# Perceiver block, stages A and B: order of exponentials, film matmuls, key steps and loads

### What is the reference?

```python
# A: cross attention onto the context (16 x 1601 x 192), 4 heads, top 32 of 1601 keys
scores = einsum(Q, K) / sqrt(32)
probs  = softmax(top_k(scores, 32))            # scattered back, zeros elsewhere
c_t    = einsum(mean_over_heads(attn), x_vision @ Wv) * text_mask
# B: film, state-space convolution, film, feed-forward
x = layernorm(x_text, g_norm_in, b_norm_in)
scale_in, shift_in = split(c_t @ W_film_in + b_film_in)
x = x * (1 + gate * scale_in) + gate * shift_in
y = irfft(rfft(x) * rfft(K_ssm))[:L] + x * D_skip   # K_ssm from powers of exp(dt * A)
scale_out, shift_out = split(c_t @ W_film_out + b_film_out)
y = y * (1 + gate * scale_out) + gate * shift_out
xt = x_text + y
xt = xt + gelu(layernorm(xt) @ W1 + b1) @ W2 + b2
return layernorm(xt, g_norm_out, b_norm_out)
# then: C attention with rope, D experts (top 2 of 8), E attention of 16 heads onto the
# whole context, F attention with memory keys and a top 64, G feed-forward
```

### What does the change do?

In stage A, ScalarE takes the last exponentials of a unit before the key copies that wait for TensorE; `row_scale` comes one round of the top 32 earlier; the context values are made for each batch on its own, batch 0's ahead of `kernel_dft`; key step 13 moves from stage A to stage B. GpSimd scales both rows of film biases by the gate and adds 1 to the scale halves, and TensorE lays them into PSUM (banks 1 and 3) before the last `mean`. In stage B both films follow each other, VectorE reads the first one from PSUM, and the gate is applied in the copy of the context values. Three value steps ahead of the feed-forward's turn become one behind it, and four at the stage's end become six. SyncE loads the weights of stage C and of the feed-forward ahead of the stacking of batch 0, which now follows the last gather. Several semaphores become one counter, `made`, with named values; the hunks that only rename such waits are left out here.

```diff
@@ -387,7 +388,7 @@
         KEY_BANK = (4, 6, 7, 4, 6, 7, 4, 6, 7, 6, 7, 6, 7, 7, 4, 5)
-        LOWS_APART, KEYS_IN_A = (12, 13), 14
+        LOWS_APART = (12,)
...
@@ -398,9 +399,9 @@
                 o = PS[:, KEY_BANK[n], 0:js.stop - js.start]
                 if n == 0:
                     pe.wait_ge(S["wk1_in"], 16)
-                    pe.wait_ge(S["ident16"], 1)
+                    pe.wait_ge(S["made"], MADE["minus16"])
                     pe.wait_ge(S["scores_sb"], 2)
-                if n < KEYS_IN_A and KEY_BANK[n] in KEY_BANK[:n]:
+                if KEY_BANK[n] in KEY_BANK[:n]:
 
                     pe.wait_ge(S["kv_lo"], n - KEY_BANK[:n][::-1].index(KEY_BANK[n]))
                 pe.wait_ge(S[f"ctxT{b}_in"], 32)
...
@@ -479,12 +480,13 @@
             act.wait_ge(S["kfreq_psum"], n + 1)
             cp(kfreq[:, n * P:(n + 1) * P], PS[:, 2 * n, 0:P]).then_inc(S["kfreq"], 1)
         SCORE_BANK = (0, 4, 0, 0)
+        FILM_BANK = (1, 3)
         WARM = 14
         LAST_CUT = 8 * P
 
         def pe_A(pe, mm, mm2):
 
-            pe.wait_ge(S["ones_set"], 1)
+            pe.wait_ge(S["made"], MADE["ones"])
             def stay_warm(n):
 
                 for _ in range(n):
...
@@ -592,6 +594,25 @@
                             coefT[:, n * 8 + k].rearrange("p b d -> p (b d)"),
                             bigT[:, n * 8 + k].rearrange("p a d -> p (a d)"), start=True, stop=True)
                 i_.then_inc(S["lag_psum"], 1)
+
+            def context_values(b):
+
+                bs = slice(b * T, (b + 1) * T)
+                if b == 0:
+                    pe.wait_ge(S["kv_lo"], 13)
+                    pe.wait_ge(S["wB_in"], 16 * 3)
+                pe.wait_ge(S["cx_out"], b + 1)
+                for o in range(2):
+                    os_, at = slice(o * P, (o + 1) * P), o * P + b * T
+                    mm(PS[:, 7, at:at + T], wB["wv0"][:, 0, os_], CX[:, 0, bs], start=True, stop=False)
+                    i_ = mm(PS[:, 7, at:at + T], wB["wv0"][0:CD1, 1, os_], CX[0:CD1, 1, bs], start=False, stop=True)
+                i_.then_inc(S["B_ct_psum"], 1)
+
+            def film_rows(f):
+
+                pe.wait_ge(S["made"], MADE["film_rows"])
+                pe.wait_ge(S["lag_raw"], 2)
+                mm(PS[:, FILM_BANK[f], :], ones[0:1, :], row_of[("film_in", "film_out")[f]], start=True, stop=False)
 
             score(0)
             score(1)
...
@@ -615,23 +636,25 @@
             pe_key(pe, mm, 12)
             pe_key_low(pe, mm, 12)
             gather(0)
+            gathered_turn(0)
             turn_powers(2)
             turn_powers(3)
-            gathered_turn(0)
             mean(2)
             lag_products(0)
             lag_products(1)
-            pe_key(pe, mm, 13)
+            context_values(0)
             kernel_dft(pe, mm, 0)
-            pe_key_low(pe, mm, 13)
             kernel_dft(pe, mm, 1)
+            for f in range(2):
+                film_rows(f)
             mean(3)
             gather(1)
             gathered_turn(1)
+            context_values(1)
 
         def act_A(act):
 
-            act.wait_ge(S["ones_set"], 1)
+            act.wait_ge(S["made"], MADE["ones"])
             nc.scalar.activation(small[:, 60:61], ones[:, 0:1], ACT.Sin)
             act.wait_ge(S["mask_in"], 16)
             nc.scalar.activation(maskrow, masku8, ACT.Identity, bias=minus_big[32:32 + B, :], scale=BIG,
...
@@ -729,18 +752,16 @@
             act_key(act, 11)
             powers_turned(1)
             act_key(act, 12)
+            exps_rest(2)
             act_key_low(act, 12)
-            exps_rest(2)
             gather_out(0)
+            cx_out(0)
             exps_all(3)
             powers_turned(2)
             powers_turned(3)
-            cx_out(0)
             lag_out(0)
             lag_out(1)
-            act_key(act, 13)
             exps_rest(3)
-            act_key_low(act, 13)
             kfreq_out(act, 0)
             kfreq_out(act, 1)
             mean_out(1)
...
@@ -827,7 +848,7 @@
                     elif i < KTOP // 8 - 1:
                         own.step(last)
                     src = rest[q]
-                    if i == 1 and r >= 1:
+                    if i == 0 and r >= 1:
                         row_scale(r - 1)
                 last.then_inc(S["topk"], 1)
...
@@ -944,6 +965,10 @@
             cmul(part(coef, 4, 4), part(coef, 0, 4), spread(wp[2], 4), 4)
             pool.drain().then_inc(S["powers"], 1)
             prob(1)
+            pool.wait_ge(S["wB_in"], 16 * 3)
+            films = rows[0:1, 0:1024].rearrange("p (f a d) -> p f a d", f=2, a=2)
+            g.tensor_scalar(films[:, :, 0, :], films[:, :, 0, :], gate[0:1, :], 1.0, ALU.mult, ALU.add)
+            g.tensor_scalar(films[:, :, 1, :], films[:, :, 1, :], gate[0:1, :], None, ALU.mult).then_inc(S["made"], 1)
             cmul(part(big, 2), part(big, 1), part(big, 1))
             cmul(part(big, 3), part(big, 2), part(big, 1))
             cmul(part(big, 4), part(big, 2), part(big, 2))
...
@@ -979,44 +1004,30 @@
         def pe_B(pe, mm, mm2):
 
-            pe.wait_ge(S["cx_out"], B)
-            pe.wait_ge(S["kfreq"], 1)
-            pe.wait_ge(S["wB_in"], 16 * 3)
-            for o in range(2):
-                os_ = slice(o * P, (o + 1) * P)
-                mm(PS[:, 0, os_], wB["wv0"][:, 0, os_], CX[:, 0, :], start=True, stop=False)
-                i_ = mm(PS[:, 0, os_], wB["wv0"][0:CD1, 1, os_], CX[0:CD1, 1, :], start=False, stop=True)
-            i_.then_inc(S["B_ct_psum"], 1)
-            def film(f):
-
-                o = PS[:, 1 + f, :]
-                if f:
-                    pe.wait_ge(S["kfreq"], 2)
-                mm(o, ones[0:1, :], row_of[("film_in", "film_out")[f]], start=True, stop=False)
-                if f == 0:
-                    pe.wait_ge(S["B_ct"], 1)
-                mm(o, ctT[:, 0, :], wB["film"][:, f, 0, :], start=False, stop=False)
-                mm(o, ctT[:, 1, :], wB["film"][:, f, 1, :], start=False, stop=True).then_inc(S["B_film_psum"], 1)
-
-            film(0)
+            pe.wait_ge(S["B_ct"], 1)
+            for f in range(2):
+                for k in range(2):
+                    i_ = mm(PS[:, FILM_BANK[f], :], ctT[:, k, :], wB["film"][:, f, k, :], start=False, stop=k == 1)
+                i_.then_inc(S["B_film_psum"], 1)
+            pe.wait_ge(S["kfreq"], 2)
             pe.wait_ge(S["xf"], 2)
-            for b, bk in ((0, 0), (1, 3)):
+            for b in range(2):
                 for f in range(2):
-                    i_ = mm(PS[:, bk, f * D:(f + 1) * D], wB["dft"][:, b, f, :], xf, start=True, stop=True)
+                    i_ = mm(PS[:, 2 * b, f * D:(f + 1) * D], wB["dft"][:, b, f, :], xf, start=True, stop=True)
                 i_.then_inc(S["B_dft_psum"], 1)
-            film(1)
-            pe_key(pe, mm, 14)
+            pe_key(pe, mm, 13)
             o = PS[:, 1, 0:D]
             for b in range(2):
                 pe.wait_ge(S["B_yf"], b + 1)
                 for f in range(2):
                     i_ = mm(o, wB["idft"][:, b, f, :], prd[:, b, f, :], start=b == 0 and f == 0, stop=b == 1 and f == 1)
             i_.then_inc(S["B_y_psum"], 1)
+            pe_key(pe, mm, 14)
             pe_key(pe, mm, 15)
             pe_key(pe, mm, 16)
-            pe_fill(pe, mm, 3)
             pe.wait_ge(S["B_h"], 1)
             pe_turn(pe, 0, work).then_inc(S["x_tp"], 1)
+            pe_fill(pe, mm, 1)
             pe.wait_ge(S["wB2_in"], 16)
             pe.wait_ge(S["xT"], XT.index("B") + 1)
             for c in range(8):
...
@@ -1032,22 +1043,19 @@
                     pe.wait_ge(S["hid"], c // 4 + 1)
                 i_ = mm(o, hid[:, c, :], wB2["w2"][:, c, :], start=False, stop=c == 7)
             i_.then_inc(S["y_psum"], 1)
-            pe_fill(pe, mm, 4)
+            pe_fill(pe, mm, 6)
 
         def act_B(act):
-            act.wait_ge(S["B_ct_psum"], 1)
-            cp(flat(ctT), PS[:, 0, 0:D]).then_inc(S["B_ct"], 1)
-
-            act.wait_ge(S["wB_in"], 16 * 3)
-            for f in range(2):
-                act.wait_ge(S["B_film_psum"], f + 1)
-                nc.scalar.activation(film_scale[f], PS[:, 1 + f, 0:D], ACT.Identity, bias=ones[:, 0:1], scale=gate[:])
-                cp(film_shift[f], PS[:, 1 + f, D:2 * D], gate[:]).then_inc(S["B_film"], 1)
+            act.wait_ge(S["B_ct_psum"], 2)
+            cp(flat(ctT), PS[:, 7, 0:D], gate[:]).then_inc(S["B_ct"], 1)
+
+            act.wait_ge(S["B_film_psum"], 2)
+            cp(film_scale, PS[:, FILM_BANK[1], 0:D])
+            cp(film_shift, PS[:, FILM_BANK[1], D:2 * D]).then_inc(S["B_film"], 1)
 
             nc.scalar.activation(small[:, 60:61], ones[:, 0:1], ACT.Gelu)
-            for n in range(14, 17):
+            for n in range(13, 17):
                 act_key(act, n)
-            act_fill(act, 2)
             act.wait_ge(S["x_tp"], XT.index("B") + 1)
             cp(flat(xnT), PS[:, 0, 0:D]).then_inc(S["xT"], 1)
             act_fill(act, 1)
...
```

(63 more changed lines are left out.)

### Where does the old version spend its time?

How to read it: one execution, slowest core, us unless ns; L and a number is a source line. 1 busy time by engine, 2 the same in 40 slices (tenths; PEclk the granted TensorE clock), 3 DMA queues, 4 the chain that set the end, 5 groups by cost and what they waited for, 6 DMA issues and landing times.

```text
span 319.6 us, 6303 instructions; the slowest of 8 cores (314.9 to 319.6 us)
## 1 busy us (share of the span) xinstructions
PE 274.6 (86%) x2655; PEld 196.6 (62%) x2655; DVE 176.2 (55%) x372; ACT 128.2 (40%) x246; POOL 75.0 (23%) x121
## 2 busy tenths in 40 slices
PE   8399999699998898796999989598999979967793
PEld 8244546295887244684878875265666739826582
DVE  4839999999840003125636438966886130393203
ACT  4145392817562103442432024235556703267030
POOL 2869577793371000001000040200000000000000
PEclk9879999958999558999999999759999997999968
DMA  6999100000500998697702069700000016000000
GB/s 179 222 328 294 40 0 0 1 0 2 155 1 2 187 269 306 133 184 264 259 7 95 2 209 309 132 2 5 2 5 4 4 29 236 0 2 0 0 2 16
DMA packets 11591, 31.04 MB, mean 97 GB/s; under 512 B 3653, under 2 KB 7753, under 8 KB 10539
## 3 DMA queue, kind: packets, MB, share of 16 engines
q1 hardware_dynamic: 11268, 30.37, 33.9%
q10 hardware_dynamic: 296, 0.28, 0.3%
HBM read 25.38 MB, written 0.13 MB: 80 GB/s over the span
## 4 chain that ended last, share of the span: by engine, by line
PE 54%; DVE 26%; issue 7%; ACT 6%; DMA 4%; POOL 2%; SPq 1%; POOLq 0%; DVEq 0%; ACTq 0%
DVE z_region L823 6%; DVE z_region L820 6%; DVE keys_region L1588 4%; PE PS L1912 4%; PE PS L1391 4%; PE PS L1418 4%; PE PS L548 4%; DMA z_region<-in_ctxT 4%; PE PS L1913 3%; PE PS L1439 3%; ACT z_region L342 3%; PE PS L454 2%; PE PS L455 2%; ACT keys_region L342 2%; PE PS L564 2%
## 5 line engine op out<-in xcount | busy, mean ns | idle before, releaser
L376 POOL TENSOR_TENSOR bn<-bn,mhalf 128x1 f32<-128x1 f32 x10 | 6.2, 620 | 182.4 <-DVE bn L359 182.4
L342 ACT ACTIVATE z_region<-PS 128x256 f32<-128x256 f32 (+9 forms) x41 | 24.1, 622 | 50.5 <-PE PS L380 21.4
L1588 DVE TENSOR_REDUCE keys_region<-PS 128x1 f32<-128x401 f32 (+1 forms) x64 | 33.8, 570 | 9.0 <-PE PS L1391 8.4
L1544 ACT ACTIVATE keys_region<-PS 124x1024 f32<-124x1024 f32 (+1 forms) x28 | 26.5, 963 | 21.0 <-PE PS L1418 20.8
L820 DVE MAX8 z_region<-z_region 128x8 f32<-128x1601 f32 x16 | 29.2, 1826 | 4.8 <-ACT z_region L342 4.5
L342 ACT ACTIVATE keys_region<-PS 128x400 bf16<-128x400 f32 (+8 forms) x48 | 21.3, 481 | 20.9 <-PE PS L408 11.4
L823 DVE MATCH_REPLACE8 z_region<-z_region 128x1601 f32<-128x1601 f32 x16 | 29.0, 1810 | 0.0
L342 ACT ACTIVATE values_region<-PS 124x256 f32<-124x256 f32 (+2 forms) x28 | 11.9, 429 | 31.1 <-PE PS L455 26.5
L1391 PE MATMUL PS<-z_region,keys_region 97*64 97x400 bf16 (+1 forms) x128 | 21.7, 380 | 1.8 <-DVE keys_region L1588 0.8
L525 PE MATMUL PS<-z_region 128*128 128x512 f32 (+1 forms) x32 | 15.7, 573 | 4.7 <-DMA z_region<-in_ctxT 4.7
L1418 PE MATMUL PS<-keys_region,z_region 100*64 100x128 bf16 (+2 forms) x416 | 18.5, 235 | 1.3 <-ACT keys_region L342 1.2
(11 more groups left out here) (325 smaller groups left out, 524.9 us busy)
## 6 DMA issues: line engine op xcount, KB each, us to landing
z_region<-keys_region SPq DMA_DIRECT2D x24, 200.1 KB, 4.9
w_region<-in_wD SPq DMA_DIRECT2D x1, 4008.0 KB, 15.6
w_region<-in_wF SPq DMA_DIRECT2D x1, 3072.0 KB, 12.9
z_region<-in_ctx SPq DMA_DIRECT2D x2, 1152.0 KB
w_region<-in_wB SPq DMA_DIRECT2D x1, 2048.0 KB, 10.9
values_region<-in_wG SPq DMA_DIRECT2D x1, 2048.0 KB, 10.6
w_region<-in_wB SPq DMA_DIRECT2D x1, 1792.0 KB
z_region<-in_ctxT SPq DMA_DIRECT2D x2, 800.5 KB, 10.8
```

Of the source, the lines that this page charges most:

```text
L342: return nc.scalar.activation(o, i, ACT.Copy, scale=scale)
L1544: nc.scalar.activation(eP[g % RING][0:r, 0:n, :], PS[0:r, 2 * (g % 2):2 * (g % 2) + n, :], ACT.Exp).then_inc(S["E_p"], 1)
L1588: v.tensor_reduce(emx[s % 2][:, n // len(PIECES), n % len(PIECES):n % len(PIECES) + 1], PS[:, piece_bank(s, n), 0:js[1] - js[0]], AXX, ALU ...
```

### What were the times without the change?

| | |
|---|---|
| time, median of 3 runs | 323.25 us (322.03 to 323.63) |
| profiled execution, its own time | 321.44 us |
| its span, slowest core | 319.6 us (cores: 314.9 to 319.6) |
| granted TensorE clock, by core | 0.909 to 0.929 |
| PE busy | 274.6 us (86%) |
| DVE busy | 176.2 us (55%) |
| ACT busy | 128.2 us (40%) |
| POOL busy | 75.0 us (23%) |
| chain that ended last | PE 54%, DVE 26%, issue 7%, ACT 6%, DMA 4%, POOL 2% |

### Did it help?

The kernel now needs 3.3% less time.

The kernel after takes 313.05 us (median of 4 runs, 311.85 to 314.49) against 323.44 us before (4 runs, 322.03 to 325.96): a ratio of 0.967, with a 95% interval of 0.962 to 0.973, so 10.4 us or 3.3% faster. The profiled execution took 313.84 us, and the spans of its cores are 303.0 to 312.3 us.

What follows compares the result with a forecast made beforehand. The prediction took TensorE as the second stage's chain: 4.0 - 1.9 + 0.8 + 2.5 + 1.7 - 2 + 2.8 = about 8 us, 5.7 after giving back some 2 and up to 0.5. It forecast 317.5 us, range 313.5 to 321.

Steps and rivals of the forecast that it cites:

- the order of loads, put at nothing: SyncE's loading of weights ahead of batch 0's stacking: the prediction's sum gave it no term.
- the forecast of 2 us: Start of the third stage: it should wait some 2 us for batch 1's stacking, as keys end only about 4 us earlier.
- The prediction's own way to a loss: Lower clock spreads over the keys, stackings land no earlier, the stage's gain is swallowed: 325 us; slower given 0.04.
- end only about 4 us earlier: Second stage: key steps 14 to 16, whose last copy releases batch 1's stacking, end only about 4 us earlier.
- kept the lower clock in stage B: Second stage: TensorE mostly at the lower clock from 104.9 to about 122 us, one film matmul pair costing 2.0 us.
- a key step that would outlast VectorE's product: Second stage: key step 13, moved under VectorE's product, may outlast it by about 2 us at the lower clock.
- as forecast (1.9): Bias rows ahead of the last mean: about 1.9 us of the 4.0 saved is given back there.
- almost without a gap: Second stage: TensorE is the chain from 103.2 to 124.2 us, through context values, both films and forward transform.
- key step 13 give back 1.7 us: First stage: key step 13 leaving it saves about 1.7 us.
- about 8 in the sum: At the feed-forward: savings less costs of the second-stage chain make it about 8 us earlier.
- The sum of 5.7 us: Whole kernel: about 8 us at the feed-forward, less the third stage's wait and two more value steps, leaves 5.7 us.
- 2 to 2.5 us given back behind it: Behind the feed-forward: some 2 us waiting for the stacking, up to 0.5 for two value steps at the stage's end.

### Why was the prediction wrong, though its direction was right?

**The main cause.** The 10.4 us (323.44 to 313.05 us) come from an earlier end of stage B (9.5 us, median over the cores) that the new order of loads lets through to stage C. Stage C may overwrite the keys' region only when batch 1's keys have been stacked, and the stacking shares the DMA engines with the weights. In the old order, from the last gather to that point took 45.6 us before the change (145.8 - 100.2, medians over cores) and 47.4 us with everything changed except the loads (148.5 - 101.1), though stage B ended 5.9 us sooner: there the DMA engines set the time, busy for 1.02 to 1.04 of the stretch from 120 to 150 us. With the new order it takes 36.0 us (137.8 - 101.8), as the weights of stage C and of the feed-forward land in stretches in which the engines were idle. With the old order of loads put back alone the kernel took 326.7 us; with the new order alone on the kernel before, 323.3 us; with the new film chain alone, 330.3 us, slower than before the change; with films and new order together, 318.4 us. Of the remaining 5.3 us the order of stage A makes 3.2 (316.25 us with it put back alone), by ending the last gather 2.8 us sooner; the placing of key and value steps was not run alone. With the films put back alone the fastest run took 313.5 us, five others 318.5 to 323.4 us, so how much of the gain hangs on the film chain once the rest is in place stays open.

The Trainium skill, on its page Trainium Kernel Development and Optimization, under Key Constraints, says that DMAs from the different issuing queues run on the same 16 DMA engines and interleave. No run here shows that for several queues, as SyncE issued all the large transfers. For its one queue the traces show the contention: with two weight loads just ahead of it the last stacking took 17.71 us to issue, with these loads moved forward 11.04 us.

**The step that failed: the order of loads, put at nothing.** The prediction took the landing of the stacking from the slowest core, where stage C waited 0.61 us, and shifted it by the earlier end of the keys. The new order of loads had no term in its sum. With the old order a shorter stage B wins nothing (326.7 us), and core 5 of the kernel before showed it: its keys were ready 7.8 us sooner than on the slowest core, and it waited 7.45 us. What the new order was worth in the changed kernel is 13.7 us. That the extra wait came out near the forecast of 2 us is luck: from the end of the layer norm to stage C's first write over the keys, medians over cores, 3.2 us after and 1.3 before, but only with the loads moved; with them put back it is 11.2 us. The prediction's own way to a loss, the lower clock spreading over the keys until the stackings land no earlier (325 us), did not come; with the old order of loads the stackings do land no earlier, but for another reason, the weights queued ahead of them.

**Too little time given to the keys.** The prediction let the key steps behind the films end only about 4 us earlier. They ended 6.7 us earlier (119.6 against 126.3 us, medians). So less was given back: stage B ended 9.5 us sooner, the first rotation of stage C began 8.5 us sooner.

**Films and transforms at the lower clock.** The prediction's sum kept the lower clock in stage B, as the slowest core had it (0.59), and took off 2 us for a key step that would outlast VectorE's product. From 102 to 120 us the mean granted clock over the eight cores was 0.68 before and 0.91 after; on the slowest core the key step took 1.34 us and held the inverse transform back by 0.6 us. From the last gather to the inverse transform the median fell from 21.2 to 11.5 us. The two cores of the kernel before that were granted 0.91 needed 17 us, so by this estimate some 4 us of the 9.7 are the clock's and the rest is fewer and better overlapped steps. The bias rows moved ahead of the last `mean` cost 1.72 us there, as forecast (1.9). The prediction also read TensorE as running almost without a gap from 103.2 to 124.2 us in the kernel before, though the row it read has it busy for 7.43 of the first 9.40 us.

**Stage A.** The prediction had key step 13 give back 1.7 us by leaving stage A, and that was wrong. The step had filled a wait for GpSimd, which the context values of batch 0 fill now; `kernel_dft` starts only 0.5 us earlier, and with the rows and more of the lower clock the last gather ends 1.6 us later, where the terms (1.7 off, 1.9 on) had it about unmoved. This offsets part of the item before: the feed-forward starts 9.4 us earlier, against about 8 in the sum.

**The range.** The sum of 5.7 us, and 313.5 us as the lower end of the range, missed 313.05 us. Two terms were off: about 8 us at the feed-forward measured 9.4, and of the 2 to 2.5 us given back behind it only 0.9 was lost by the first rotation of stage C, which leaves 8.5 us there. The two profiled executions differ by only 7.6 us at the end (321.44 and 313.84 us), the medians by 10.4 us; the other 2.8 us come from runs that no trace shows.

**Open.** Why the lower clock leaves the films is not settled. With the films alone changed the mean from 102 to 120 us was already 0.89, but from 96 to 102 us it fell from 1.00 to 0.82; with stage A's order put back these were 0.90 and 0.74, and in the kernel after 0.91 and 0.89. But with the films put back they were 0.88 and 0.93 in the one execution traced. So the film chain alone is enough to move the lower clock off the films and the rest of the change is enough too; the order of stage A takes part of it off the last gather. What decides where it falls was not isolated.

### What carries over to other kernels?

When a chain of compute is shortened, look at what the DMA engines must move between its start and the next stage's first overwrite, and add up that time on its own: here the DMA engines were busy for 0.82 of the 45 us from the last gather to that overwrite, on the slowest core, behind a chain that looked like pure TensorE time. Read that wait on the quick cores too, not only on the slowest: a core that had the faster clock by chance has already run the experiment. Load large weights in a stretch with idle engines, ahead of the transfers that the next stage waits for, even when their own user is not waiting. Neither half need pay alone: the loads alone left the time at 323.3 us, and the film chain alone made it 330.3 us.

### What did the runs show of the hardware that was not expected?

A stacking of keys, 12 copies of 200 KB from SBUF to SBUF, keeps the DMA engines full (share 1.03) at 185 GB/s, while the stretch that holds most of the weight loads reaches 352 GB/s at the same share (1.02), and stage D's weights alone 423 GB/s (share 1.02, core 4 of the kernel after, 140 to 145 us). The same 12 copies took SyncE 9.4 us to issue on an idle queue and, with the old order of loads put back, 16.4 to 17.7 us behind the weights, single issues up to 3.87 us on core 0. And a shorter chain of compute made the whole kernel 2.4% slower: the film chain alone put the last gather 3.3 us later and started the last stacking 6.8 us sooner, and the stacking, behind weights already queued, gave none of that back.
